# Value projection moved behind the query/key projection and into another bank, with one copy taking it out

## The diff under test

The eight matmuls of the value projection of turn n+3 move from part 4 to part 2 of the step, straight behind the query/key projection of turn n+4, and write `values_bank` instead of `m_bank`. Before them TensorE waits for the copy of `values_bank` to `oT`; the next products of probabilities wait for the copy of the values. ScalarE takes the values out in one copy of 256 columns, over a view with both groups, in part 1, where two copies of 128 columns ran in part 3. In steps that are no bursts the transposed scores of pair 4 move ahead of the scores of pair 5, and those of pair 5 behind the products `weigh(n, 1)`.

```diff
--- before.py
+++ after.py
@@ -147,6 +147,13 @@
 
             return values[r][:, :, :, :].rearrange("p t (b c) w -> p (t b) c w", c=PER_GROUP)[:, g::IN_SHARE]
 
+        def of_turn(r):
+
+            every = values[r][:, :, :, :].rearrange("p t h w -> p (t h w)")
+            share, group = PER_GROUP * IN_SHARE * 32, PER_GROUP * 32 + SUMS
+            return bass.AP(tensor=every.tensor, offset=every.offset,
+                           ap=[every.ap[0], [share, TILES * SHARES], [group, IN_SHARE], [32, PER_GROUP], [1, HEAD]])
+
         ring = [ctx.enter_context(nc.psum_tensor(f"ring{i}", [P, 2, 512], FP32)) for i in range(3)]
         values_bank = ctx.enter_context(nc.psum_tensor("values_bank", [P, 512], FP32))
         m_bank = ctx.enter_context(nc.psum_tensor("m_bank", [P, 512], FP32))
@@ -708,6 +715,14 @@
                         else:
                             last = nc.scalar.copy(qk32[i][:, :, :], src)
                         last.then_inc(qk32_ready, 1)
+                    if p == 1 and live(n + 3):
+
+                        act.wait_ge(v_done, (n + 3) + 1)
+                        act.wait_ge(set_up, VALUES_SET)
+                        if live(n - 1):
+                            act.wait_ge(pv_done, (n - 1) * GROUPS + GROUPS)
+                        src = values_bank[:, 0:TOKENS].rearrange("p (b g c d) -> p b g c d", g=IN_SHARE, c=PER_GROUP, d=HEAD)
+                        nc.scalar.copy(of_turn((n + 3) % RING), src).then_inc(v_ready, 1)
                     if p == 3 and group_at(n) is not None:
 
                         group = group_at(n)
@@ -723,16 +738,6 @@
                             nc.scalar.activation(hT[j][:, :], src, ACT.Gelu, bias=biasd[run][:, col:col + 1]).then_inc(h_ready, 1)
                         if n >= TURNS:
                             nc.scalar.activation(spare[:, len(BURSTS) + group:len(BURSTS) + group + 1], bqs[:, :], ACT.Exp)
-                    if p == 3 and live(n + 3):
-
-                        act.wait_ge(v_done, (n + 3) + 1)
-                        act.wait_ge(set_up, VALUES_SET)
-                        if live(n - 1):
-                            act.wait_ge(pv_done, (n - 1) * GROUPS + GROUPS)
-                        src = m_bank[:, 0:TOKENS].rearrange("p (b c d) -> p b c d", c=PER_GROUP, d=HEAD)
-                        for g in range(IN_SHARE):
-                            last = nc.scalar.copy(of_group((n + 3) % RING, g)[:, :, :, SUMS * g:SUMS * g + HEAD], src[:, g::IN_SHARE])
-                        last.then_inc(v_ready, 1)
                     if p == 4 and live(n - 1):
 
                         act.wait_ge(oT2_done, (n - 1) + 1)
@@ -769,6 +774,8 @@
                         pe.wait_ge(v_ready, turn + 1)
                         if turn > 0:
                             pe.wait_ge(oT_ready, (turn - 1) + 1)
+                        if live(turn + 3):
+                            pe.wait_ge(v_ready, (turn + 3) + 1)
                     a, g2 = divmod(g, IN_SHARE)
                     for k in range(TILES):
                         for c in range(PER_GROUP):
@@ -903,6 +910,19 @@
                                 last = nc.tensor.matmul(m_bank[cols, a * TOKENS:(a + 1) * TOKENS], wmat[:, cols], xnT[(n + 4) % 2][:, :],
                                                         start=(a == 0), stop=(a == 1), skip_group_check=True)
                         last.then_inc(qk_done, 1)
+                    if p == 2 and live(n + 3):
+                        wv = projections[(n + 3) // ITEMS][2]
+                        if live(n + 2):
+                            pe.wait_ge(v_ready, (n + 2) + 1)
+                        if live(n - 1):
+                            pe.wait_ge(oT_ready, (n - 1) + 1)
+                        pe.wait_ge(xnT_ready, (n + 3) + 1)
+                        for t in range(TILES):
+                            for cols in QUARTERS:
+                                at = slice(t * P + cols.start, t * P + cols.stop)
+                                last = nc.tensor.matmul(values_bank[cols, t * P:(t + 1) * P], xnT[(n + 3) % 2][:, at], wv,
+                                                        start=(t == 0), stop=(t == TILES - 1), skip_group_check=True)
+                        last.then_inc(v_done, 1)
                     if p == 3 and live(n):
                         exp_side(n, 2)
                         exp_side(n, 3)
@@ -918,16 +938,7 @@
                         weigh(n, 0)
                     if p == 4 and group_at(n) is not None:
                         down(group_at(n))
-                    if p == 4 and live(n + 3):
-                        wv = projections[(n + 3) // ITEMS][2]
-                        fill_m(pe, v_ready, (n + 3) + 1)
-                        for t in range(TILES):
-                            for cols in QUARTERS:
-                                at = slice(t * P + cols.start, t * P + cols.stop)
-                                last = nc.tensor.matmul(m_bank[cols, t * P:(t + 1) * P], xnT[(n + 3) % 2][:, at], wv,
-                                                        start=(t == 0), stop=(t == TILES - 1), skip_group_check=True)
-                        last.then_inc(v_done, 1)
-                    if p == 5 and live(n):
+                    if p == (5 if n in BURSTS else 4) and live(n):
                         exp_side(n, 4)
                     if p == 5 and group_at(n) is not None:
                         up(group_at(n))
@@ -937,10 +948,12 @@
                         for t in range(TILES):
                             last = nc.tensor.transpose(m_bank[:, t * P:(t + 1) * P], o[:, t, :], ident[:, :])
                         last.then_inc(oT2_done, 1)
-                    if p == 5 and live(n):
+                    if p == 5 and live(n) and n in BURSTS:
                         exp_side(n, 5)
                     if p == 5 and live(n):
                         weigh(n, 1)
+                    if p == 5 and live(n) and n not in BURSTS:
+                        exp_side(n, 5)
                     if p == 6 and (live(n + 5) or live(n - 3)):
                         fill_m(pe, *((yT_ready, (n - 3) + 1) if live(n - 3) else (xnT_ready, (n + 5) + 1)))
                         pe.wait_ge(xy_ready, norm_steps(n))
```

## What the kernel has to compute

```python
x = x + attention_a(layernorm(x))      # 32 items, 256 tokens, width 128, 16 heads of 8, two masked score entries
x = x + ffn(layernorm(x))              # 8 experts, top 2 per item by the pooled mean, hidden 64, exact gelu
x = x + attention_b(layernorm(x))      # same shape, own weights, scale 1/sqrt(128)
x = x + ffn(layernorm(x))
# attention: softmax(q k^T) v per head, then the output projection, everything float32
```

## Where the time went without the edit

| | |
|---|---|
| time, median of 3 (lowest to highest) | 978.38 us (978.36 to 979.65) |
| the profiled execution: its time, its span | 981.27 us, 979.1 us |
| TensorE, matmul busy | 901.1 us (92%) |
| VectorE busy | 786.2 us (80%) |
| ScalarE busy | 774.3 us (79%) |
| GpSimd busy | 666.3 us (68%) |
| granted TensorE clock | 0.979 of full speed |
| chain that ended last | TensorE 61%, ScalarE 15%, VectorE 9%, GpSimd 5%, issue 5% |

### One profiled run, no edit

How to read it: one execution, slowest core, us unless ns; L and a number is a source line. 1 busy time by engine, 2 the same in 40 slices (tenths; PEclk the granted TensorE clock), 3 DMA queues, 4 the chain that set the end, 5 groups by cost and what they waited for, 6 DMA issues and landing times.

```text
span 979.1 us, 33453 instructions
## 1 busy us (share of the span) xinstructions
PE 901.1 (92%) x13102; PEld 472.2 (48%) x13102; DVE 786.2 (80%) x1394; ACT 774.3 (79%) x1299; POOL 666.3 (68%) x1280
## 2 busy tenths in 40 slices
PE   2579999999999999999999999999999998999875
PEld 1234545445545454455545555455554554554433
DVE  1678888898988888888898888888888878778533
ACT  2168888888888898888988888888888887887863
POOL 8455666667775886768676886768688586764441
PEclk9889999999999999999999999999999999999986
DMA  6576545554444544544444454544454444344001
GB/s 186 150 229 203 149 149 167 150 152 143 132 140 129 151 144 110 151 126 143 128 141 141 133 137 124 147 130 140 128 143 129 146 140 140 109 138 127 4 23 44
DMA packets 144716, 132.02 MB, mean 135 GB/s; under 512 B 9616, under 2 KB 127536, under 8 KB 144432
## 3 DMA queue, kind: packets, MB, share of 16 engines
q1 hardware_dynamic: 143456, 128.49, 44.7%
q10 hardware_dynamic: 1104, 1.41, 0.5%
HBM read 73.76 MB, written 55.57 MB: 132 GB/s over the span
## 4 chain that ended last, share of the span: by engine, by line
PE 61%; ACT 15%; DVE 9%; POOL 5%; issue 5%; DMA 3%; POOLq 1%; ACTq 1%; SPq 0%; DVEq 0%
PE values_bank L775 21%; PE ring L790 11%; PE ring L804 10%; ACT probs L670 8%; DVE nmax L599 6%; PE m_bank L915 4%; PE m_bank L968 3%; PE m_bank L950 3%; PE m_bank L927 2%; ACT hT L723 2%; PE m_bank L938 2%; ACT oT L697 2%; ACT L714 2%; DMA k_stack<-scratch 2%; PE ring L841 1%
## 5 line engine op out<-in xcount | busy, mean ns | idle before, releaser
L599 DVE TENSOR_REDUCE nmax<-ring 128x4 f32<-128x1024 f32 x512 | 605.3, 1219 | 91.8 <-PE ring L790 91.2
L670 ACT ACTIVATE probs<-ring 128x1024 f32<-128x1024 f32 x512 | 518.4, 1025 | 51.2 <-PE ring L804 44.2
L775 PE MATMUL values_bank<-probs,values 128*32 128x256 f32 x4096 | 277.2, 384 | 0.9 <-ACT probs L670 0.8
L790 PE MATMUL ring<-k_stack,q_stack 64*128 64x256 bf16 x2048 | 201.5, 277 | 27.9 <-DMA k_stack<-scratch 18.1
L490 POOL TENSOR_SCALAR xy<-x,mv,rstd 128x128 f32<-128x128 f32 x256 | 200.7, 794 | 7.9
L804 PE MATMUL ring<-q_stack,k_stack 64*128 64x256 bf16 x2048 | 189.6, 273 | 9.6 <-DVE nmax L599 8.0
L775 PEld LDWEIGHTS values_bank<-probs,values 128*32 128x32 f32 x4096 | 116.3, 109 | 77.1 <-issue 36.8
L790 PEld LDWEIGHTS ring<-k_stack,q_stack 64*128 64x128 bf16 x2048 | 70.0, 95 | 156.7 <-issue 83.3
L414 POOL TENSOR_SCALAR mparts<-nmax 128x32 bf16<-128x32 f32 x64 | 13.9, 217 | 178.5 <-DVE nmax L599 178.0
L804 PEld LDWEIGHTS ring<-q_stack,k_stack 64*128 64x128 bf16 x2048 | 77.9, 94 | 95.4 <-issue 51.7
L506 POOL TENSOR_TENSOR rest<-qk,parts 128x512 f32<-128x512 f32 x64 | 74.2, 1160 | 5.4
(11 more groups left out here) (102 smaller groups left out, 1028.8 us busy)
## 6 DMA issues: line engine op xcount, KB each, us to landing
q_stack<-scratch SPq DMA_DIRECT2D x128, 256.0 KB
k_stack<-scratch SPq DMA_DIRECT2D x128, 256.0 KB
scratch<-parts SPq DMA_DIRECT2D x128, 192.0 KB, 2.2
scratch<-parts SPq DMA_DIRECT2D x128, 128.0 KB, 2.3
scratch<-parts SPq DMA_DIRECT2D x128, 64.0 KB, 2.5
out<-x SPq DMA_DIRECT2D x16, 256.0 KB, 2.8
x<-in_x SPq DMA_DIRECT2D x3, 768.0 KB, 6.5
q_stack<-maxT SPq DMA_DIRECT2D x128, 12.0 KB
```

The lines of the kernel that those rows point to most:

```text
L599: nc.vector.tensor_reduce(dst, src, axis=AX.X, op=ALU.max, negate=True).then_inc(max_done, 1)
L670: nc.scalar.activation(probs[g % 2][:, c:c + 2, :, :], pair_of("exps", n, p)[:, :, :].rearrange("p x (k q) -> p x k q", k=TILES), ACT.Exp) ...
L775: last = nc.tensor.matmul(values_bank[32 * c:32 * (c + 1), a * TOKENS:(a + 1) * TOKENS], values[turn % RING][:, k, PER_GROUP * g + c, :], ...
L790: last = nc.tensor.matmul(pair_of("scores", turn, p)[:, a, t * TOKENS:(t + 1) * TOKENS], q_stack[z][rows, p, t * P:(t + 1) * P], k_stack[z ...
```

## A guess before measuring

The prediction took TensorE, busy 12.52 of 12.67 us a turn, as the bound. Gains of 2.3 us from 46 plain turns and 3.2 us from 16 bursts sum to 5.5 us, giving 973 us, range 962 to 984.

## On the chip

The edit hardly moved the run time (-0.37%).

| | before | after |
|---|---|---|
| median of 20 runs (lowest to highest) | 979.10 us (975.99 to 983.56) | 975.78 us (970.65 to 981.24) |
| ratio | 1 | 0.9963, 95% interval 0.9950 to 0.9976 |
| span of the profiled execution | 979.1 us | 970.2 us |

The change makes the kernel 0.37% faster. Executions of one kernel spread by about 1%, and the profiled one of the changed kernel is among its quickest, so the two spans differ by more than the medians. The length of a plain turn repeats to 0.01 us within a profile, and most of what follows is read from it.

The account below looks back on a forecast made before the run.

Parts of the forecast that it names:

- TensorE set the pace before the change: Steady state: TensorE, busy 12.52 of 12.67 us, sets the turn; only less TensorE time or a removed TensorE wait pays.
- the projection's 0.58 us are only moved and stay in the sum: Value projection on TensorE: its 0.58 us, from its start to the next scores, is moved and not saved.
- a break between scores and another kind of work costs 0.10 us and two of them go: Plain step on TensorE: the new order joins two pairs of score runs, removing two breaks of 0.10 us, 0.20 us.
- TensorE lost under 0.1 us to ScalarE's copy ahead of the transposes of `o`: Between value projection and attention output transposes: the copy leaves the short path, but had cost TensorE under 0.1 us.
- the loop has 0.37 us of slack and that the delay decides: Row maxima loop: 0.37 us slack against pair 3's scores up to 0.58 us later; some 0.4 us would be covered.
- a plain turn gains 0.05 us, 2.3 us in all: Plain turns: with the delay covered, each of 46 gains 0.05 us, 2.3 us together.
- the bursts have more work of TensorE alone and gain 0.2 us each, 3.2 us: The 16 bursts: more work of TensorE alone, so 0.2 us gained in each, 3.2 us together.
- The way to the slower side, the loop taking the full delay: Row maxima loop: 0.21 us more per plain turn, half won back, ending at 982 us; chance of slower 0.28.

## Review

### Why the kernel became only a little faster, and what of the prediction held

The work is a pipeline of turns; a plain turn is one without a part of the expert network, a burst one with it, and the ring is the three buffers of PSUM that all scores go through. The change makes a plain turn 0.17 us shorter in the first layer (12.77 to 12.60 us) and 0.08 us in the second (12.68 to 12.60 us), and the kernel 0.37% faster, 979.1 to 975.8 us. TensorE's own row of work became much shorter than that, by 0.46 us a turn in the second layer; the loop of the row maxima took the rest back. That loop goes from the transpose of the maxima over the projections and the scores of pairs 3 and 4 to VectorE's maxima, GpSimd's split and the next transpose. The proof is one edit on VectorE: with two statistics instructions moved out of the loop into a wait of VectorE, the changed kernel's plain turn fell from 12.60 to 12.22 us and the kernel to 0.9849 of the time before, with nothing touched on TensorE; in the kernel before the same edit gave nothing (0.9988, 0.9969 to 1.0008). The chain of waits of the changed kernel shows the loop closing (start, us, what):

```profile
492.80 0.23 PE m_bank L897 x2
...
495.48 0.44 PE values_bank L923 x16
495.92 0.32 PE ring L797 x4
...
498.27 0.34 PE ring L797 x4
...
498.63 0.47 DVE nmax L606
...
501.67 2.25 DVE nmax L606 x2
...
504.07 0.23 POOL mparts L421
...
505.00 0.26 POOL mparts L427
...
505.39 0.23 PE m_bank L897 x2
```

From one transpose, 492.80, to the next, 505.39, is 12.59 us, the length of the turn. In the kernel before, the chain runs over TensorE from the scores of pair 3 (500.51) past the next transpose (510.38), and over ScalarE for some 1.5 us of each turn; VectorE's maxima and GpSimd's split are not in it.

The prediction said 973 us, 0.6% faster than the 978.4 us known then, with a range of 962 to 984; measured were 975.8 us and 0.37%. Direction and range held; point by point:

- That TensorE set the pace before the change, busy 12.52 of 12.67 us: right in the main. The edit on VectorE without effect shows that the loop of the maxima did not; but once a turn TensorE waited for ScalarE's exponentials to free a buffer of the ring, 0.18 us, and the prediction did not have that wait.
- That the projection's 0.58 us are only moved and stay in the sum: wrong, and the largest miss in the plain turn. The stretch from the query/key projection to the next scores was 1.18 us, and 1.44 us with the value projection in it, so the projection costs 0.26 us there, 0.32 us less than 0.58. Some 0.18 us of the 1.18 were the wait for ScalarE (the products, of the same tile shape and number, take 1.00 us to the next scores), which the projection now fills. Another 0.11 us is the change of tile shape: the query/key projection is followed by the value projection, of its own shape, after 0.89 us, not after 1.00. The last 0.03 us is the projection's own distance to the next scores, 0.55 us where it was 0.58.
- That a break between scores and another kind of work costs 0.10 us and two of them go: right. The scores of pair 4 are followed by other scores after 0.23 us (498.20 to 498.43), where with the projection behind them it was 0.32 us (502.86 to 503.18); the transposed scores of pair 5 likewise (500.33 to 500.56), where with the products behind them it was 0.33 us (504.76 to 505.09).
- That TensorE lost under 0.1 us to ScalarE's copy ahead of the transposes of `o`, put at nothing in the sum: it was 0.10 us (0.41 us from the last scores to the transposes before, 0.31 us after), as much as a break.
- Not in the prediction: with the transposed scores of pair 5 behind the products, their exponentials are later, and the scores of pair 7 wait for them. They start 0.39 us behind the transposed scores of pair 6 (501.46 to 501.85), where it was 0.23 us (507.00 to 507.23). That costs 0.16 us. The balance of TensorE's row is then 0.32 + 0.20 + 0.10 - 0.16, 0.46 us, and 12.68 less 0.46 is 12.22 us, what the changed kernel reaches once the loop is short.
- That the loop has 0.37 us of slack and that the delay decides: the mechanism was right, the delay was mis-sized. It was feared at 0.4 to 0.58 us and was 0.26 us. A loop of 12.67 less 0.37, 12.30 us, plus 0.26 is 12.56 us, close to the 12.59 us measured.
- That a plain turn gains 0.05 us, 2.3 us in all: too little. The 46 plain steps in the middle gave 5.1 us, 4.4 of them in the first layer. There the transposes of the attention output stood 0.62 us behind the scores of pair 2 and 3, waiting for ScalarE, which takes out queries and keys with two instructions to add the biases; with the value projection between, it is 0.53 us. This 0.09 us was not seen, as all rows were taken from the second layer. The rows from the first layer, two before and two after:

```profile
172.46 0.60 PE L804 MATMUL ring<-q_stack,k_stack 64*128 64x256 bf16 x8
173.08 0.66 PE L915 MATMUL m_bank<-ident,oT 128*128 128x128 f32 x4
171.03 0.60 PE L811 MATMUL ring<-q_stack,k_stack 64*128 64x256 bf16 x8
171.56 0.66 PE L935 MATMUL m_bank<-ident,oT 128*128 128x128 f32 x4
```

- That the bursts have more work of TensorE alone and gain 0.2 us each, 3.2 us: wrong. The 13 bursts in the middle are 0.44 us shorter in the profiles, but in one of them, step 56, the granted clock was 1.2 GHz for some microseconds before the change and 2.4 GHz throughout after it. That step took 17.61 us before, and 16.68 us in another profile with the projection in its old place and the clock at 2.4 GHz. With this in its place, an estimate, the change made the bursts some 0.5 us longer. Six of them grew by 0.10 to 0.14 us, to 16.88 us. In every kernel with the projection moved these take 16.88 to 16.95 us where the clock stays at 2.4 GHz, in every one without 16.75 to 16.78 us. The trace shows the wait: ScalarE needs some 3 us to load its table and to make the four `hT` that the expert network's second matmuls read. Before, the value projection ran in that time, and TensorE waited under 0.1 us; with the projection gone, it waits 0.53 us. One such burst, from the first expert matmuls to the second, the first three rows before, the last two after:

```profile
362.08 1.93 PE L817 MATMUL ring<-normT,wd 128*32 128x256 f32 x32
363.83 0.62 PE L927 MATMUL m_bank<-wa,xnT 128*32 128x128 f32 x16
365.00 0.39 PE L833 MATMUL ring<-biasu_parts,pick 96*128 96x256 bf16 x2
357.90 1.93 PE L824 MATMUL ring<-normT,wd 128*32 128x256 f32 x32
360.90 0.39 PE L840 MATMUL ring<-biasu_parts,pick 96*128 96x256 bf16 x2 [0.53 <-ACT hT L738]
```

  That is 2.92 us with the projection inside and 3.00 us without it, so taking it away won nothing there, while at its new place it costs 0.26 us, or 0.17 us in the first layer. Too much forecast here and too little in the plain turns nearly made up for each other, so the closeness of the total, 973 against 975.8 us, is in part luck.
- The way to the slower side, the loop taking the full delay, did not happen with both parts together. Each part alone does end slower, but by other waits than that: with only the new order of the scores of pairs 4 and 5 the kernel came to 1.0016 of the time before, as pair 7 waits, and with only the move of the projection to 1.0041, as TensorE waits 0.38 us at the scores of pair 5 for the maxima of pair 4. In the change the products run in that wait. With only pair 5 put behind the products, and pair 4 left in its old place, the plain turn is already 12.60 us.
- The copy of 256 columns in place of two of 128 took ScalarE from 0.46 to 0.40 us and changed nothing in the turn (12.60 us with either).

The page "TensorEngine Tiling (Array Packing)" of the Trainium skill states under "Key Properties" that a change of tiling mode drains TensorE. The trace agrees, with 0.10 to 0.11 us for one change. The page "Perfetto Trace Analysis" of the Trainium skill, under "Identifying the Most-Contended Engine", names the engine of the highest occupancy as the one to improve first, and calls matmul busy time a poor measure of headroom for TensorE. The second is borne out here: with TensorE busy 12.27 us of 12.59 at most 0.32 us seemed left, and 0.38 us were won, since the busy time itself fell to 12.21 us. With TensorE's matmul time set aside, the highest occupancy in the turn is VectorE's, 11.52 us of 12.59, and the cure was indeed on VectorE; yet it was the order of its work and not the amount, as the limit was a loop over three engines.

Left open: how much of the opening is the change's, since the second split of the maxima came at 50.9 to 53.4 us in the eight profiles, in no order that goes with the edits. The granted clock of the first 66 us was 0.90 of 2.4 GHz before and 0.79 after; in the eight profiles it was 0.87 to 0.90 in the three kernels with the projection in its old place and 0.77 to 0.87 in the five with it moved. Whether the move lowers it, and what that costs, is not shown.

### What to carry to other kernels

Before filling one engine's gaps, measure the loops that cross engines: how long each is, and how much shorter than the turn, because a saving on one engine gives no more than the distance to the next longest loop. Work is cheapest behind work of its own tile shape and in front of a wait that exists anyway; there a projection of 0.58 us cost 0.26. Look also at what the work was covering where it stood: in the bursts it had filled a wait for ScalarE, and taking it away won nothing. Before a step's gain is put down to a change, compare the granted clock of the two steps. When a change pulls a new limit into view, look along that loop for independent work that stands in it only by program order, and move it into a wait: here such a move of two small instructions took off another 1.1% of the time, three times what the change gave.

### What the runs showed of the hardware

The query/key projection, 8 matmuls of 256 columns in float32 on quarters of the columns, was followed after 0.89 us by work of the same tile shape; the probability products, of the same number and size, after 1.00 us by scores on half the rows. Two scores in a row were 0.22 us apart, a score and a projection 0.32 us. So one change of shape took 0.10 to 0.11 us each way. The type of the numbers changes there too, from float32 to bfloat16, but that adds nothing which shows here: four float32 transposes were followed after 0.59 us both by products in float32 (496.61 to 497.20 in the changed kernel) and by scores in bfloat16 (500.87 to 501.46), each of another shape than the transposes. In the program order of the kernel before, a plain step has nine runs of scores between other work; an estimate from these rows is 18 changes, some 1.9 us of its 12.68.
